# Second block of a two-block image network: the input's residual row first in a group on GpSimd, and the mix by 64-row column tiles

## Chip, cores and metric

The kernel runs on one core of a Trainium2 chip. The metric is the device time of one execution in microseconds, the median of several runs; the profile is of one further execution of the same program.

## What is computed

Two transformer blocks with windowed attention, one behind the other, on 32 images of 56 x 56 places with 96 features, in float32. The first block (windows of 7 x 7, shifted, 12 heads, cosine attention) is not touched. The second has windows of 8 x 8 and 6 heads of 16:

```python
xn = layernorm(x, g1, b1)                          # over the 96 features
windows = window_partition(xn, 8)                  # 64 tokens each
q, k, v = split(windows @ w_qkv + b_qkv)           # 6 heads of 16
attn = softmax(q / 4 @ k.T)
x = x + (attn @ v) @ w_proj + b_proj
h = gelu(layernorm(x, g2, b2) @ w_fc1 + b_fc1)     # 384 wide
return x + h @ w_fc2 + b_fc2
```

## The kernel before

The second block (plain_block) takes the 1568 windows in 196 groups of eight, that is four pairs of windows; a pair has 128 tokens (TT), one to a partition. Each engine runs its own list of steps once per group, and the steps of one pass belong to different groups: a step called with d works on group g + d. Every engine works strictly in the order of its list (the calls at the end of each body), waits on semaphores by name (did[...]), and 36 passes are written out in one turn of a loop (run_groups).

TensorE's list (lines 1324 to 1348): scores(0), turns of the exponentials, turn_mixed(-2), keys(1), queries(1), turn_x1(-3), mix(-1), values(1), project(-2), output(-4), turn_x(2), and the three hidden chunks of the MLP (-3) with turns between them. GpSimd's list (lines 1605 to 1612): power_x1(-3) and norm_x1(-3), the normalisation of the first residual x1, two instructions each; power_x(2) and norm_x(2), the same for the input; residual_x(1), which adds a constant row to the input into x_res; residual_x1(-3); then high_x(2) and low_x(2), which split the turned input that ScalarE copied out of PSUM (copy_x, line 1393) into two parts for the keys' and queries' products. norm_x feeds TensorE's turn_x, and norm_x1 feeds turn_x1.

SyncE's queue issues all DMAs, in one order per group n (lines 1191 to 1195): load(n) of the input into one of two buffers x_in, which waits until residual_x and norm_x have read group n - 2 from that buffer (lines 1170 and 1171); spread(n - 2), which puts the keys of a group, k_hat, into their heads' own columns, k_heads, for the scores (lines 1176 to 1180); store(n - 8) of the result.

mix (lines 1237 to 1246) multiplies the turned exponentials, probT, by the values of two heads, v_heads, for a group's four pairs and three pairs of heads. A matmul there has 32 tokens as its stationary columns, so four of them fill the 128 columns of the array side by side; they lie in four column tiles and write 32 PSUM partitions each. Moving are V = 34 columns. values, project and output use 64 stationary columns (HALF), two tiles side by side. The first block has a mix of its own (line 494) with tiles of 32 columns and 49 moving ones.

Of the kernel before, what the change touches and what calls it, by code (L numbers as in the profile page):

```python
# [42 lines left out]
HALF = 64  # L43
# [53 lines left out]
def bcast(ap, axis, count):  # L97

    dims = [list(d) for d in ap.ap]
    dims.insert(axis, [0, count])  # L100
    return bass.AP(ap.tensor, ap.offset, dims)
# [19 lines left out]
def exists(group, groups):  # L121
    return not isinstance(group, int) or 0 <= group < groups
# [838 lines left out]
def plain_block(nc, cfg, src, dst, par, const, psum):  # L961
# [6 lines left out]
    HP = heads // 2  # L968
    SC = heads * WIN
    BC = J * WIN  # L970
    TT = 2 * WIN
    QT = HALF + WIN
    V = 2 * D + 2
    ctx = ExitStack()
    with ctx:

        def sb(name, shape, dtype=F32):
            return ctx.enter_context(nc.sbuf_tensor(f'{cfg.name}_{name}', shape, dtype))
        did = {name: ctx.enter_context(nc.semaphore(f'{cfg.name}_{name}')) for name in STEPS}

        def upto(group, index=0, per=1):
            return count_for(group, index, per, groups)
# [4 lines left out]
        psO = psum['mixed']  # L987
# [29 lines left out]
        v_heads = sb('v_heads', [128, 2, WINDOWS, HP, V])  # L1017
# [3 lines left out]
        probT = sb('probT', [128, PAIRS, HP, QT])  # L1021
# [128 lines left out]
        def moved(g, parity):  # L1150
            return 0 if isinstance(g, int) and g < 0 else dma_total(parity, g // 2 + 1)
# [4 lines left out]
        with nc.Block() as block:  # L1156
# [48 lines left out]
            def _(pe):  # L1205

                def body(g, phase):

                    def parity(d):
                        return (phase + d) % 2  # L1210
# [26 lines left out]
                    def mix(d):  # L1237
                        if exists(g + d, groups):
                            pe.wait_ge(did['v_heads'], upto(g + d))
                            pe.wait_ge(did['probT'], upto(g + d, PAIRS - 1, PAIRS))  # L1240
                            pe.wait_ge(did['mixed'], upto(g + d - 1))
                            for p in range(PAIRS):
                                for hp in range(HP):
                                    for rows in range(0, TT, 32):
                                        last = nc.tensor.matmul(psO[rows:rows + 32, (p * HP + hp) * V:(p * HP + hp + 1) * V], probT[:, p, hp, rows:rows + 32], v_heads[:, parity(d), 2 * p + rows // HALF, hp, :], start=True, stop=True)  # L1245
                            last.then_inc(did['mixed_made'], 1)

                    def turn_mixed(d):
# [82 lines left out]
                    queries(1, B)  # L1331
                    turn_x1(-3)
                    mix(-1)
                    free(('k_hat', 1), ('hid', -4, 1, CHUNKS), ('x2', -5), ('v_heads', 0))
                    values(1, A)
# [203 lines left out]
            def _(pool):  # L1539

                def body(g, phase):

                    def parity(d):
                        return (phase + d) % 2

                    def residual_x(d):
                        if exists(g + d, groups):
                            pool.wait_ge(s_load[parity(d)], moved(g + d, parity(d)))
                            pool.wait_ge(did['x1'], upto(g + d - 4))
                            nc.gpsimd.tensor_tensor(x_res[:, (phase + d) % 4], x_in[:, parity(d)], bcast(res_row1[0:TT, :], 1, PAIRS), ALU.add).then_inc(did['x_res'], 1)  # L1550
# [10 lines left out]
                    def norm_x(d):  # L1561
                        if exists(g + d, groups):
                            pool.wait_ge(did['moments'], upto(g + d))
                            pool.wait_ge(did['x_turned'], upto(g + d - 1))
                            nc.gpsimd.tensor_tensor(x_norm[:, :, :], x_in[:, parity(d)], bcast(moments[:, :, 0], 2, DIM), ALU.subtract).then_inc(did['x_centred'], 1)
                            pool.wait_ge(did['x_centred'], upto(g + d))
                            pool.wait_ge(did['rstd'], upto(g + d))
                            nc.gpsimd.tensor_tensor(x_norm[:, :, :], x_norm[:, :, :], bcast(rstd[:, :], 2, DIM), ALU.mult).then_inc(did['x_norm'], 1)
# [12 lines left out]
                    def residual_x1(d):  # L1581
                        if exists(g + d, groups):
                            pool.wait_ge(did['x1'], upto(g + d))
                            pool.wait_ge(did['x2'], upto(g + d - 4))
                            nc.gpsimd.tensor_tensor(x1_res[:, (phase + d) % 4], x1[:, parity(d)], bcast(row_fc2[0:TT, :], 1, PAIRS), ALU.add).then_inc(did['x1_res'], 1)

                    def power_x1(d):
                        if exists(g + d, groups):
                            pool.wait_ge(did['moments2'], upto(g + d))
                            pool.wait_ge(did['rstd2'], upto(g + d - 1))  # L1590
                            nc.gpsimd.tensor_tensor(var_eps2[:, :], moments2[:, :, 1], epsilon[:, :], ALU.add).then_inc(did['var_eps2'], 1)
                            pool.wait_ge(did['var_eps2'], upto(g + d))
                            pool.wait_ge(did['x1_norm'], upto(g + d - 1))
                            nc.gpsimd.tensor_tensor(rstd2[:, :], var_eps2[:, :], half_power[:, :], ALU.pow).then_inc(did['rstd2'], 1)  # L1594

                    def norm_x1(d):
                        if exists(g + d, groups):
                            pool.wait_ge(did['moments2'], upto(g + d))
                            pool.wait_ge(did['x1_turned'], upto(g + d - 1))
                            nc.gpsimd.tensor_tensor(x1_norm[:, :, :], x1[:, parity(d)], bcast(moments2[:, :, 0], 2, DIM), ALU.subtract).then_inc(did['x1_centred'], 1)  # L1600
                            pool.wait_ge(did['x1_centred'], upto(g + d))
                            pool.wait_ge(did['rstd2'], upto(g + d))
                            nc.gpsimd.tensor_tensor(x1_norm[:, :, :], x1_norm[:, :, :], bcast(rstd2[:, :], 2, DIM), ALU.mult).then_inc(did['x1_norm'], 1)

                    power_x1(-3)
                    norm_x1(-3)
                    power_x(2)
                    norm_x(2)
                    residual_x(1)
                    residual_x1(-3)  # L1610
                    high_x(2)
                    low_x(2)
                run_groups(pool, groups, 36, body)
def two_blocks(nc, x, out, params, const):
    scratch = nc.dram_tensor("between_blocks", [IMAGES, SIDE, SIDE, DIM], F32, kind="Internal").ap()
# [78 lines left out]
```

## Time and profile before

| | before |
|---|---|
| time, median of 3 runs | 7286.8 us (7279.05 to 7288.39) |
| the profiled execution | 7294.14 us, its span 7292.3 us |
| busy TensorE matmul / weights | 95% / 74% of the span |
| busy VectorE / ScalarE / GpSimd | 82% / 84% / 73% |
| mean granted clock of TensorE | 0.988 of full speed |
| DMA, 16 engines | some 14% of their time |

The first block takes the span to about 4500 us, the second the rest. Busy shares are means over both. The profile lists for an instruction's line the busy time, the mean of one, the idle time of its engine just before it and what ended that idle time; "issue" there means that nothing the profile shows ended it.

### The profile page before, as it was taken

The numbers are of one execution on the slowest core, as the hardware profiler recorded it, in microseconds if no ns is written. First come the engines' busy times: TensorE is split into PE (matmuls) and PEld (weight loads), VectorE is DVE, ScalarE is ACT, GpSimd is POOL, SyncE is SP. The second block draws the span as 40 slices with busy tenths as digits, with TensorE's granted clock in tenths as the row PEclk, the third lists the DMA queues.
The fourth block names the chain that finished last, engine by engine and source line by source line (L and its number), as shares of the span: only waits on it lengthen the run. The fifth ranks groups of instructions, "written<-read, shape, count | busy, mean of one in ns | idle before, by whom it ended". The sixth has DMA issues, their size and how long they took to land. (4 is left out here: it accounts for less than half of the span.)

```text
span 7292.3 us, 343768 instructions
## 1 busy us (share of the span) xinstructions
PE 6893.7 (95%) x127358; PEld 5365.7 (74%) x127358; DVE 5951.8 (82%) x12726; ACT 6132.2 (84%) x11052; POOL 5293.3 (73%) x5958
## 2 busy tenths in 40 slices
PE   6999999999999999999999995999999998999998
PEld 4777777777777777777777774777777777777777
DVE  5888888888888888888888884777777777777776
ACT  5999999999999999999999994777777777777777
POOL 3777777777777777777777775776676676776765
PEclk9999999999999999999999997999999999999999
DMA  0111111111111111111111111111111111111111
GB/s 21 29 30 30 30 30 30 29 29 30 30 29 30 30 29 31 29 28 31 30 30 30 29 28 26 44 46 45 43 45 46 45 46 43 45 46 45 46 45 40
DMA packets 367729, 254.62 MB, mean 35 GB/s; under 512 B 271816, under 2 KB 347336, under 8 KB 366152
## 3 DMA queue, kind: packets, MB, share of 16 engines
q1 hardware_dynamic: 366154, 233.04, 12.4%
q8 instruction: 1060, 17.37, 1.0%
q14 instruction: 515, 4.22, 0.2%
HBM read 78.64 MB, written 77.07 MB: 21 GB/s over the span
## 5 line engine op out<-in xcount | busy, mean ns | idle before, releaser
L880 POOL TENSOR_TENSOR swin_score<-swin_score,swin_top 113x588 f32<-113x588 f32 x1024 | 1204.3, 1176 | 740.6 <-DVE swin_top L752 740.1
L623 ACT ACTIVATE swin_probT<-swin_ps_probs 128x339 f32<-128x339 f32 x2048 | 924.6, 451 | 196.9 <-PE swin_ps_probs L480 176.9
L480 PE MATMUL swin_ps_probs<-swin_ident,swin_prob 113*128 113x113 f32 x6144 | 991.6, 270 | 7.1 <-ACT swin_probT L623 7.1
L480 PEld LDWEIGHTS swin_ps_probs<-swin_ident,swin_prob 113*128 113x128 f32 x6144 | 668.1, 141 | 354.8 <-issue 321.3
L747 DVE TENSOR_TENSOR swin_score<-swin_ps_scores,swin_bias_tab 113x588 f32<-113x588 f32 x1024 | 777.6, 759 | 173.5 <-PE swin_ps_scores L470 172.3
L752 DVE TENSOR_REDUCE swin_top<-swin_score 113x12 f32<-113x588 f32 x1024 | 769.2, 751 | 0.2
L1574 POOL TENSOR_TENSOR plain_xT_high<-plain_xT,plain_one 96x512 fp32r<-96x512 f32 x196 | 203.5, 1038 | 765.0 <-ACT plain_xT L1398 765.0
L629 ACT ACTIVATE swin_prob<-swin_score 113x588 f32<-113x588 f32 x1024 | 719.2, 702 | 5.8 <-POOL swin_score L880 2.9
L783 DVE SCALAR_TENSOR_TENSOR swin_x<-swin_y,swin_y_rstd,swin_x_res 98x96 f32<-98x96 f32 x1024 | 604.1, 647 | 0.8 <-POOL swin_y_rstd L898 0.7
L1441 DVE TENSOR_REDUCE plain_top<-plain_ps_scores 128x6 f32<-128x384 f32 x784 | 429.9, 548 | 192.8 <-PE plain_ps_scores L1233 192.8
L494 PEld LDWEIGHTS swin_ps_mixed<-swin_probT,swin_v_heads 128*32 128x32 f32 x24576 | 422.4, 109 | 223.8 <-issue 145.8
L470 PE MATMUL swin_ps_scores<-swin_k_heads,swin_q_hat 32*64 32x196 f32 (+1 forms) x12288 | 577.7, 347 | 4.8 <-DVE swin_score L747 4.8
L563 PE MATMUL swin_ps_dense<-swin_w_fc,swin_hid 128*98 128x96 f32 x6144 | 575.9, 250 | 1.2 <-ACT swin_hid L700 1.2
L494 PE MATMUL swin_ps_mixed<-swin_probT,swin_v_heads 128*32 128x49 f32 x24576 | 563.0, 210 | 3.0 <-DVE swin_mixedT L760 1.3
L563 PEld LDWEIGHTS swin_ps_dense<-swin_w_fc,swin_hid 128*98 128x98 f32 x6144 | 557.9, 167 | 1.5 <-ACT swin_hid L700 1.5
L1305 PE MATMUL plain_ps_dense<-plain_w_fc,plain_hid 128*64 128x96 f32 x9408 | 446.0, 252 | 71.5 <-ACT plain_v_heads L1390 70.2
L1305 PEld LDWEIGHTS plain_ps_dense<-plain_w_fc,plain_hid 128*64 128x64 f32 x9408 | 409.6, 140 | 105.9 <-ACT plain_v_heads L1390 102.7
L1369 ACT ACTIVATE plain_prob<-plain_score 128x384 f32<-128x384 f32 x784 | 389.0, 520 | 109.0 <-DVE plain_score L1443 102.3
L1363 ACT ACTIVATE plain_probT<-plain_ps_probs 128x384 f32<-128x384 f32 x784 | 383.3, 489 | 112.8 <-PE plain_ps_probs L1262 99.5
L886 POOL TENSOR_TENSOR swin_x_res<-swin_x_in,swin_res_row 98x384 f32<-98x384 f32 x256 | 256.4, 1001 | 290.7 <-DVE swin_x L783 235.2
L1375 ACT ACTIVATE plain_hid<-plain_ps_dense,plain_b_fc 128x512 f32<-128x512 f32 x588 | 404.5, 688 | 71.0 <-PE plain_ps_dense L1215 51.7
L1443 DVE TENSOR_TENSOR plain_score<-plain_ps_scores,plain_top 128x384 f32<-128x384 f32 x784 | 437.1, 558 | 26.9
(191 smaller groups left out, 20517.7 us busy)
## 6 DMA issues: line engine op xcount, KB each, us to landing
swin_k_heads<-swin_k_hat SPq DMA_DIRECT2D x1024, 36.8 KB
plain_x_in<-between_blocks SPq DMA_DIRECT2D x784, 48.0 KB, 2.3
plain_k_heads<-plain_k_hat SPq DMA_DIRECT2D x392, 96.0 KB, 2.1
out_dram<-plain_x SPq DMA_DIRECT2D x784, 48.0 KB
swin_x_in<-in_x SPq DMA_DIRECT2D x224, 136.5 KB
between_blocks<-swin_x SPq DMA_DIRECT2D x224, 136.5 KB
swin_x_in<-in_x SPq DMA_DIRECT2D x224, 19.5 KB
between_blocks<-swin_x SPq DMA_DIRECT2D x224, 19.5 KB
```

What stands on the lines that cost most here:

```text
L470: last = nc.tensor.matmul(psS[half * HALF:half * HALF + rows, band, 0:BC], q_hat[part, parity(d), w * WIN:w * WIN + rows], k_heads[part, p ...
L480: last = nc.tensor.transpose(psP[:, n * QT:(n + 1) * QT], prob[0:QT, p, 2 * hp:2 * hp + 2, :].rearrange('p h k -> p (h k)'), ident[0:QT, 0 ...
L494: last = nc.tensor.matmul(psO[32 * band:32 * band + 32, first:first + WIN], v_heads[:, (phase + d) % 4, 2 * p + half, band, n, :], probT[: ...
L563: last = nc.tensor.matmul(psM[0:TT, bank, p * DIM:(p + 1) * DIM], hid[:, c, p * TT:(p + 1) * TT], w_fc2[:, c, :], start=c == 0, stop=c == ...
L623: nc.scalar.activation(to, psP[:, 0:3 * QT], ACT.Copy).then_inc(did['probT'], 1)
L629: nc.scalar.activation(prob[0:QT, p, :, 0:WIN], score[0:QT, p % 2, :].rearrange('p (h k) -> p h k', k=WIN), ACT.Exp).then_inc(did['prob'], 1)
L747: nc.vector.tensor_tensor(score[0:QT, p % 2, :].rearrange('p (b n) -> p b n', b=BANDS), psS[0:QT, :, 0:BC], kind, ALU.add).then_inc(did['s ...
L752: nc.vector.tensor_reduce(top[0:QT, p % 2, :], score[0:QT, p % 2, :].rearrange('p (h k) -> p h k', k=WIN), AX.X, ALU.max).then_inc(did['to ...
L783: last = nc.vector.scalar_tensor_tensor(x1[:, p, :], y[:, p, :], y_rstd[:, p:p + 1], x_res[:, (phase + d) % 4, p, :], ALU.mult, ALU.add)
L880: nc.gpsimd.tensor_tensor(view, view, bcast(top[0:QT, p % 2, :], 2, WIN), ALU.subtract).then_inc(did['shifted'], 1)
L1305: last = nc.tensor.matmul(psM[rows:rows + HALF, bank, p * DIM:(p + 1) * DIM], hid[:, c, p * TT + rows:p * TT + rows + HALF], w_fc2[:, c, : ...
L1443: nc.vector.tensor_tensor(shifted, from_psum, bcast(greatest, 3, WIN), ALU.subtract).then_inc(did['shifted'], 1)
```

## The change

GpSimd's residual_x(1) becomes the first call of the group's list instead of the fifth. In the mix the loop over the 128 token rows of a pair goes in steps of 64 (HALF) instead of 32, so that a group has 48 matmuls with 64 stationary columns in place of 96 with 32; what they compute is the same.

```diff
                             for p in range(PAIRS):
                                 for hp in range(HP):
-                                    for rows in range(0, TT, 32):
-                                        last = nc.tensor.matmul(psO[rows:rows + 32, (p * HP + hp) * V:(p * HP + hp + 1) * V], probT[:, p, hp, rows:rows + 32], v_heads[:, parity(d), 2 * p + rows // HALF, hp, :], start=True, stop=True)
+                                    for rows in range(0, TT, HALF):
+                                        last = nc.tensor.matmul(psO[rows:rows + HALF, (p * HP + hp) * V:(p * HP + hp + 1) * V], probT[:, p, hp, rows:rows + HALF], v_heads[:, parity(d), 2 * p + rows // HALF, hp, :], start=True, stop=True)
                             last.then_inc(did['mixed_made'], 1)
@@
+                    residual_x(1)
                     power_x1(-3)
                     norm_x1(-3)
                     power_x(2)
                     norm_x(2)
-                    residual_x(1)
                     residual_x1(-3)
                     high_x(2)
                     low_x(2)
```

## Rows read from the trace of the kernel before

**Rows 1.** Groups by line, 4628.13 to 7121.66 us: xcount | busy us, mean ns | idle before

```profile
L1305 PE MATMUL plain_ps_dense<-plain_w_fc,plain_hid 128*64 128x96 f32 x8448 | 400.3, 252 | 65.4 <-ACT plain_v_heads L1390 65.3
...
L1282 PE MATMUL plain_ps_dense<-plain_w_qkv,plain_xT 128*64 128x48 f32 x5632 | 208.9, 224 | 34.6 <-issue 34.6
...
L1245 PE MATMUL plain_ps_mixed<-plain_v_heads,plain_probT 128*32 128x34 f32 x16896 | 182.5, 198 | 0.0
...
L1591 POOL TENSOR_TENSOR plain_var_eps<-plain_moments,plain_epsilon 128x4 f32<-128x4 f32 x176 | 35.3, 200 | 6.9 <-issue 6.9
```

**Rows 2.** Who waited for whom, same stretch: us in total, times, longest us

```profile
PE plain_ps_scores L1233 <- DMA plain_k_heads<-plain_k_hat: 63.8, 114, 1.7
...
PE plain_ps_dense L1282 <- issue: 34.6, 34, 1.8
...
PE plain_ps_scores L1233 <- issue: 13.4, 4, 3.7
PE plain_ps_dense L1290 <- issue: 13.0, 19, 1.2
```

**Rows 3.** The DMA queue's own waits, same stretch

```profile
SPq L1174 <- POOL plain_x_res L1550: 676.7, 176, 8.5
```

**Rows 4.** The chain that ended last, 5980 to 6040 us: start us, us, what

```profile
5990.09 1.01 POOL plain_x_res L1550
...
5996.11 2.11 DMA plain_k_heads<-plain_k_hat
...
5998.34 1.12 PE plain_ps_scores L1233 x48
```

**Rows 5.** Instructions in order of time, TensorE's scores near 7220 us: start us, us

```profile
7217.99 1.12 PE L1233 MATMUL plain_ps_scores<-plain_k_heads,plain_q_hat 32*64 32x128 f32 x48
...
7231.30 1.12 PE L1233 MATMUL plain_ps_scores<-plain_k_heads,plain_q_hat 32*64 32x128 f32 x48
```

**Rows 6.** Instructions in order of time, one group near 5970 us

```profile
5966.65 0.64 PE L1313 MATMUL plain_ps_turn<-plain_ident,plain_x_norm 128*96 128x128 f32 x4
...
5969.12 1.28 POOL L1579 TENSOR_TENSOR plain_xT_low<-plain_xT,plain_xT_high 96x512 fp32r<-96x512 f32 x1
...
5972.54 0.83 POOL L1603 TENSOR_TENSOR plain_x_norm<-plain_x_norm,plain_rstd 128x384 f32<-128x384 f32 x1
...
5974.60 0.60 PE L1321 MATMUL plain_ps_turn<-plain_ident,plain_x_norm 128*96 128x128 f32 x4
5974.93 0.74 DVE L1454 TENSOR_SCALAR plain_k_hat<-plain_ps_dense,plain_b_qk 96x512 f32<-96x512 f32 x1
...
5975.13 1.03 PE L1245 MATMUL plain_ps_mixed<-plain_v_heads,plain_probT 128*32 128x34 f32 x96
...
5976.10 1.14 PE L1282 MATMUL plain_ps_dense<-plain_w_qkv,plain_xT 128*64 128x48 f32 x32
...
5976.28 1.00 POOL L1550 TENSOR_TENSOR plain_x_res<-plain_x_in,plain_res_row 128x384 f32<-128x384 f32 x1
...
5977.07 0.85 PE L1290 MATMUL plain_ps_dense<-plain_w_proj,plain_mixedT 96*64 96x96 f32 x16
5977.24 1.00 POOL L1585 TENSOR_TENSOR plain_x_res<-plain_x,plain_row_fc 128x384 f32<-128x384 f32 x1
5977.28 0.99 ACT L1390 ACTIVATE plain_v_heads<-plain_ps_dense 64x384 f32<-64x384 f32 x2 [1.23 <-PE plain_ps_dense L1282]
...
5978.33 2.20 PE L1305 MATMUL plain_ps_dense<-plain_w_fc,plain_hid 128*64 128x96 f32 x48 [0.42 <-ACT plain_v_heads L1390]
...
5980.46 0.64 PE L1313 MATMUL plain_ps_turn<-plain_ident,plain_x_norm 128*96 128x128 f32 x4
```

**Rows 7.** Instructions in order of time, the first block's mix

```profile
3003.54 0.55 PE L494 MATMUL swin_ps_mixed<-swin_probT,swin_v_heads 128*32 128x49 f32 x24
```

**Rows 8.** Instructions in order of time, TensorE, values near 4928 us

```profile
4928.01 0.32 PE L1282 MATMUL plain_ps_dense<-plain_w_qkv,plain_xT 128*64 128x48 f32 x4 [1.33 <-issue]
```

**Rows 9.** Instructions in order of time, TensorE, scores near 5107 us

```profile
5106.70 2.00 PE L1233 MATMUL plain_ps_scores<-plain_k_heads,plain_q_hat 32*64 32x128 f32 x48 [3.39 <-issue]
```

## Prediction

> **What bounds the kernel now.** I read the page first, and its busy shares mislead: TensorE is counted busy nearly throughout, but its matmuls overlap in that count, so it doesn't say who waits. The change touches the second block alone, so the second view is the groups of instructions in one long stretch of it, 4628.13 to 7121.66 us: power_x1 of line 1591 runs once a group and 176 times there [rows 1], so a group takes 2493.5 / 176 = **14.17 us**. The third view, who waited for whom in that stretch [rows 2], is to be read by asking which waits stand on TensorE. There are three. It waits 63.8 us at the scores for the keys' DMA, in 114 of 176 groups (0.36 us a group); 34.6 + 13.0 = 47.6 us inside the values and the projection, put down to "issue", that is to nothing the profile shows (0.27 us a group, 53 cases); and 13.4 us at the scores in four cases, also "issue".
>
> Why the keys are late is seen in the DMA queue's own waits: the load of line 1174 waits 676.7 us for residual_x on GpSimd [rows 3], and the queue is in order: the spread of a group's keys stands behind that load. The chain [rows 4] tells one round of it: residual_x starts at 5990.09, the keys' DMA follows at 5996.11 and lands 2.11 us later, and the scores start at 5998.34, at once. So residual_x, which stands ninth on GpSimd behind eight normalising instructions, holds up a DMA that has nothing to do with it. Without any wait at the scores TensorE goes round in 7231.30 - 7217.99 = 13.31 us [rows 5].
>
> **The move of residual_x.** It adds and removes no work: one instruction of GpSimd, and the load's four DMAs, come earlier. GpSimd then does it right after low_x. In the group of [rows 6] low_x ends at 5969.12 + 1.28 = 5970.40, so residual_x would end near 5971.4 in place of 5977.28, 5.9 us earlier. Its own waits (an input loaded a group ago, an x1 four groups old) are long met. The load's other wait, x_norm of the same group, was met a group before. The queue then issues its four loads (some 4.9 us in the chain, from 5991.1 to the keys' DMA at 5996.11) until about 5976.3; the spread, next behind them, needs k_hat, which ends at 5974.93 + 0.74 = 5975.67, so it is not held; with the 2.2 us from the DMA's start to the scores the keys are ready near 5978.5, and the scores after this group don't start before 5984. This wait (63.8 us) goes altogether, with some 5 us to spare; the stores behind the spread go earlier too and nobody waits for them. VectorE's statistics also get their input earlier, which is worth nothing, since VectorE is not the bound.
>
> What is late next? Everything that residual_x is moved past on GpSimd comes one instruction later: power_x1, norm_x1, power_x and norm_x. One place costs 5977.24 - 5976.28 = 0.96 us [rows 6]. norm_x ends where residual_x starts now, 5976.28, over 4 us before the turn that reads it (5980.46), and bears it. norm_x1 is different, for it lies on a ring that closes **within one group**: turn_x on TensorE, copy on ScalarE, high_x, low_x, power_x1, norm_x1 on GpSimd, turn_x1 on TensorE, then mix, values, projection, MLP output, and turn_x again. In [rows 6]: turn_x starts at 5966.65 and norm_x1 ends at 5972.54 + 0.83 = 5973.37, **6.72**. turn_x1 starts at 5974.60, 1.23 us later, so this ring has slack now. From turn_x1 to the next turn_x is 5980.46 - 5974.60 = **5.86**. When TensorE waits for GpSimd, it needs a little to start; the nearest row is its wait for ScalarE's values (5977.28 + 0.99 to 5978.33: 0.06 us), and its first weights must still be loaded, so I take **0.10** (bounds 0.05 and 0.25, both estimates around that row). With residual_x in it the ring is 6.72 + 0.96 + 0.10 + 5.86 = 13.64, more than TensorE's own 13.31: the wait moves from the scores to turn_x1.
>
> **The mix.** 96 matmuls of 32 output rows become 48 of 64. The array's columns are all used either way: four column tiles with 24 rounds before, two tiles with 24 rounds after. So the rounds stay 24, and the question is what a round costs. Mix: a row of 96 takes 1.03 us [rows 6], of which the last matmul alone is 0.20 [rows 1] and the offset of its companions 0.02, so (1.03 - 0.22) / 23 = 0.0352 us a round, for 32 weight columns and 34 moving columns, 66 in all. Values, already 64 wide: (1.14 - 0.23) / 15 = 0.0607 for 64 + 48 = 112. MLP output: (2.20 - 0.26) / 23 = 0.0843 for 64 + 96 = 160 [rows 1, 6]. From values to output a column costs 0.00049 us; going down by 32 + 14 columns from values gives 0.038, against 0.0352 measured, and the first block's mix, 32 + 49 = 81 columns in 8 rounds of three, measures (0.55 - 0.22) / 7 = 0.047 against 0.0455 [rows 7]. So a round costs its weight columns **plus** its moving columns, whatever the number of tiles. The new round of 64 + 34 columns is 0.0607 - 14 x 0.00049 = **0.0538**: wider tiles with as many rounds are slower. The block: 24 x 0.0538 = 1.29, against 5976.10 - 5975.13 = 0.97 now. Of the 0.97 the rounds are 0.845, and 0.125 is lost where the tiling changes from 32 to 64; between values and projection, both 64 wide, nothing is lost (16 x 0.0607 = 0.97 = 5977.07 - 5976.10). The new mix is followed by its own tiling, so that loss is out of the 1.29 already, and the values' first round should start at pace: I take **+0.28 us** a group, a little under 1.29 - 0.97 = 0.32. Bounds: 0 (the wider weights hide) and +0.45.
>
> All of it is on the ring: 13.64 + 0.28 = **13.92**. TensorE alone would be 13.31 + 0.28 = 13.59, so it waits 0.33 us a group at turn_x1.
>
> **The instruction waits.** The mix issues 192 instructions (weights and matmuls) in 0.97 us, the densest place in the block; the waits put down to "issue" stand right behind it, in the values or the projection. [rows 8] shows one: 1.33 us of nothing before the values' last four matmuls. The profile doesn't name a cause; that the instructions themselves arrive too late is my reading. After the change the 192 instructions from the mix's start reach to the end of the projection, 1.27 + 0.97 + 0.85 = 3.1 us in place of 0.97 [rows 6], and the 2.1 us between are more than the longest of these waits, 1.8 [rows 2]. I take nine tenths of the 0.27 us to go (bounds: none and all).
>
> **The sum.** Ring 13.92; left of the instruction waits 0.03; the four long waits at the scores, 13.4 us over 176 groups, 0.08, stay, for they lie outside the mix; behind each the scores take 2.00 us in place of 1.12 [rows 4, 9], and the steps behind them are slow too, an estimate of 2 us each time, 0.05; GpSimd's own issue waits, 6.9 us, 0.04 [rows 1]. Together 14.12 us, against 14.17: 0.05 x 196 groups = 10 us less. The first block is untouched. Against the profiled execution (span 7292.3, its time 7294.1) that is some 7284; this execution lies 7 us above the median of the runs, 7286.8, so against the median it is **7277 us**. Two gains (0.36 and 0.24) meet two losses (a new wait of 0.33, and 0.28), and little is left.
>
> **Rivals.**
> The instruction waits stay (the slower side). If they come from the transfers that share the DMA engines and not from the mix's density, their full 0.27 stays on a ring that now has no slack: 14.12 - 0.03 + 0.27 = 14.36, 0.19 x 196 = 37 us more than now, **7324**. For it: no row names their cause. Against it: all 53 stand within the two steps behind the mix. It turns the sign once more than about a third of the 0.27 remains (0.03 + 0.05 = 0.08).
> The narrow round has a floor: 34 columns cost as much as the values' 48, 0.0607 a round. Then the block is 24 x 0.0607 = 1.46, the mix +0.45 us in place of +0.28 (by the same allowance of 0.04), and 0.17 x 196 = 33 us are added: **7310**. Against it: at 32 rows the rounds of 34 and of 49 columns differ (0.035 and 0.047). The Trainium skill's page TensorEngine Tiling (Array Packing), section Instruction Overhead, speaks for this rival: a matmul with few moving columns takes as long as one with about 60. By that rule the time would be the 7310; the trace's two 32-row rounds, both below 60 columns and unlike, speak against it.
> The wider mix is free: its weights load behind the other tile's matmuls and only the moving columns count. Then the ring is 13.64 and the group 13.84: 0.33 x 196 = 65 us less, **7222**. Against it: the 32- and 64-row rounds above fall on one line only if weight columns count. A ring that is shorter than I think (GpSimd's instructions overlapping more) goes the same way, in part.
> The move does nothing: the load is held by something else and the keys stay late. No row shows such a wait; then the wait at the scores stays, the mix is still slower, and the time is within some 10 us of now.
>
> **How the numbers follow.** 0.2% is 14.6 us, about what a measurement of this kernel can tell from no change. Forecast 0.46, 7262 to 7290 by its own terms (mix +0.22 to +0.32, some of the start's bounds): of it 0.20 faster, 0.26 same. Wider mix free or ring shorter 0.20, all faster. Floor 0.12: 0.05 same, 0.07 slower. Instruction waits stay 0.17: 0.04 same, 0.13 slower. Move without effect 0.05: 0.02, 0.02, 0.01. Faster 0.42, same 0.37, slower 0.21. The range 7240 to 7318 leaves out the far parts of the free mix and of the staying waits.
>
> **What would show it.** In the profile after: the load no longer waits for residual_x and the scores' wait for the keys' DMA is gone (the move works); a new wait of TensorE at turn_x1 for norm_x1 of line 1603, some 0.3 us in most groups (the ring); a mix row of 48 with 1.4 to 1.5 us in place of 1.03, the values starting 1.25 to 1.3 us behind it (the rounds); "issue" at the values and projection under 8 us in the same stretch. If the wait at turn_x1 is missing, the ring is shorter than I made it and the time lower; if the mix's start to the values' is under 1.1, the round's rule is wrong; if "issue" stays at 40 us or more, the time is above 7300.

## Result: 0.24% slower, and the profile after

The changed kernel takes **7300.6 us** (median of 15 runs, 7293.95 to 7303.28) beside 7282.2 us for the kernel before in the same comparison (15 runs, 7271.78 to 7290.35): ratio 1.0024, 95% interval 1.0016 to 1.0032. The prediction was 7277 us with faster as the likeliest sign; the sign was wrong, the time lies in the range. The profiled execution took 7302.08 us (span 7300.2), 1.5 above its median; that of before, 7294.14, lay 12 above the longer series' median.

Who waited for whom in the changed kernel, 4628.13 to 7121.66 us (total, times, longest), as in [rows 2] of before: first TensorE's matmuls, then its weight loads, then the DMA queue.

```profile
PE plain_ps_dense L1305 <- ACT plain_v_heads L1390: 73.0, 176, 0.4
PE plain_ps_probs L1262 <- ACT plain_probT L1363: 40.1, 176, 0.2
PE plain_ps_scores L1233 <- issue: 13.2, 4, 3.5
...
PEld plain_ps_turn L1321 <- POOL plain_x_norm L1603: 82.7, 172, 0.6
...
SPq L1174 <- POOL plain_x_res L1550: 615.9, 176, 6.2
```

The wait of the scores for the keys' DMA (63.8 us in [rows 2]) is gone, and so is every wait put down to "issue" at the values and the projection (34.6 and 13.0). In their place the weights of turn_x1 wait for norm_x1 in 172 of 176 groups. The queue's load still waits for residual_x nearly as long as in [rows 3], but from a point so early that nobody behind it is late.

The groups by line in the same stretch: xcount | busy us, mean ns | idle before (answers [rows 1]).

```profile
L1305 PE MATMUL plain_ps_dense<-plain_w_fc,plain_hid 128*64 128x96 f32 x8446 | 387.3, 248 | 73.0 <-ACT plain_v_heads L1390 73.0
...
L1245 PE MATMUL plain_ps_mixed<-plain_v_heads,plain_probT 128*64 128x34 f32 x8448 | 280.5, 225 | 0.0
...
L1282 PE MATMUL plain_ps_dense<-plain_w_qkv,plain_xT 128*64 128x48 f32 x5632 | 196.8, 223 | 0.0
...
L1550 POOL TENSOR_TENSOR plain_x_res<-plain_x_in,plain_res_row 128x384 f32<-128x384 f32 x176 | 175.0, 994 | 7.4 <-issue 7.4
...
L1591 POOL TENSOR_TENSOR plain_var_eps<-plain_moments,plain_epsilon 128x4 f32<-128x4 f32 x176 | 34.9, 198 | 0.0
```

Again 176 groups. That count resolves only 14.17 / 176 = 0.08 us; the starts of turn_x do better. From its first to its last in the stretch a group takes 14.17 us before (4637.53 to 7116.77 us, 175 groups) and **14.18** after (4640.72 to 7107.81, 174 groups). Over the whole block (4477.29 to 7227.58 us before, 4479.33 to 7234.27 after, 195 groups) it is 14.104 and 14.128: less in both, since the block's first groups are short (the first 10.11 us).

One group in order of time (start us, us; answers [rows 6]):

```profile
5999.92 0.64 PE L1313 MATMUL plain_ps_turn<-plain_ident,plain_x_norm 128*96 128x128 f32 x4
...
6003.63 0.99 POOL L1550 TENSOR_TENSOR plain_x_res<-plain_x_in,plain_res_row 128x384 f32<-128x384 f32 x1
...
6006.76 0.82 POOL L1603 TENSOR_TENSOR plain_x_norm<-plain_x_norm,plain_rstd 128x384 f32<-128x384 f32 x1
6007.64 0.39 PEld L1321 LDWEIGHTS plain_ps_turn<-plain_ident,plain_x_norm 128*96 128x96 f32 x4 [0.48 <-POOL plain_x_norm L1603]
6007.64 0.64 PE L1321 MATMUL plain_ps_turn<-plain_ident,plain_x_norm 128*96 128x128 f32 x4
...
6008.21 1.59 PE L1245 MATMUL plain_ps_mixed<-plain_v_heads,plain_probT 128*64 128x34 f32 x48
...
6009.63 1.12 PE L1282 MATMUL plain_ps_dense<-plain_w_qkv,plain_xT 128*64 128x48 f32 x32
...
6010.58 0.85 PE L1290 MATMUL plain_ps_dense<-plain_w_proj,plain_mixedT 96*64 96x96 f32 x16
...
6013.97 0.64 PE L1313 MATMUL plain_ps_turn<-plain_ident,plain_x_norm 128*96 128x128 f32 x4
```

turn_x to turn_x1 takes 6007.64 - 5999.92 = 7.72 us, turn_x1 to the next turn_x 6.33: a ring of 14.05 us. norm_x1 ends at 6007.58 and turn_x1 starts 0.06 later. From the mix's start to the values' start are 1.42 us for 24 rounds, 0.059 us each; the values then take 0.95 for 16 rounds, 0.059 each too. A round of 34 moving columns costs what one of 48 costs: that is the rival of the floor. The rest of this document calls it a stall when TensorE's matmuls of the mix, the values or the projection wait for "issue".

### The profile page after: what moved, and what is told of

Read it like the earlier page. It is cut to its first block and busy times, and to the rows that moved or that the text cites. A ratio compares the mean times of both kernels' runs of the same rounds, so it can differ in the third digit from the quotient of the medians.

```text
span 7300.2 us, 324942 instructions
## 1 busy us (share of the span) xinstructions
PE 7002.5 (96%) x117950; PEld 5412.0 (74%) x117950; DVE 5923.6 (81%) x12726; ACT 6131.9 (84%) x11052; POOL 5287.5 (72%) x5958
## 5 line engine op out<-in xcount | busy, mean ns | idle before, releaser
L1390 ACT ACTIVATE plain_v_heads<-plain_ps_dense 64x384 f32<-64x384 f32 x392 | 192.0, 490 | 377.0 <-PE plain_ps_dense L1282 374.7
L1262 PEld LDWEIGHTS plain_ps_probs<-plain_ident,plain_prob 128*128 128x128 f32 x2352 | 262.6, 142 | 278.9 <-issue 252.2
L1262 PE MATMUL plain_ps_probs<-plain_ident,plain_prob 128*128 128x128 f32 x2352 | 411.8, 284 | 57.3 <-ACT plain_probT L1363 54.0
```

The lines of the kernel that those rows point to most:

```text
L1262: last = nc.tensor.transpose(psP[:, hp * QT:(hp + 1) * QT], prob[0:QT, p, 2 * hp:2 * hp + 2, :].rearrange('p h k -> p (h k)'), ident[0:QT, ...
```

## Experiments

Two theories of the size of the loss. A: at 64 weight columns a round costs the same up to at least 48 moving columns (the larger of the two numbers decides). B: weight columns plus moving columns, as predicted. Beside it two questions on the waits: is the new one the ring's, and do the "issue" waits come from the mix's density? (In the texts of the first four experiments the letters A, B and C stand for other theories, which the first of them tells.)

| kernel | residual_x | mix | us, median | ratio, 95% interval |
|---|---|---|---|---|
| before | old place | 32 rows | 7282.2 | 1 |
| after | first | 64 rows | 7300.6 | 1.0024 (1.0016 to 1.0032) |
| row_first_only | first | 32 | 7287.4 | 1.0017 (1.0008 to 1.0026) |
| mix64_only | old place | 64 | 7280.0 | 1.0006 (0.9997 to 1.0015) |
| row_middle_mix32 | behind norm_x1 | 32 | 7219.4 | 0.9925 (0.9911 to 0.9939) |
| row_middle_mix64 | behind norm_x1 | 64 | 7253.9 | 0.9969 (0.9958 to 0.9980) |
| mix64_17col | first | 64, halves of 17 columns | 7576.7, one run | |
| mix32_17col | behind norm_x1 | 32, halves of 17 columns | 7876.3, one run | |
| turn_after_mix | behind norm_x1 | 32, ahead of turn_x1 | 7254.8 | 0.9962 (0.9950 to 0.9974) |
| mix_split | behind norm_x1 | 32, in two halves | **7189.8** | 0.9872 (0.9857 to 0.9886) |
| row_first_split | first | 32, in two halves | **7189.3** | 0.9869 (0.9854 to 0.9884) |
| split_only | old place | 32, in two halves | 7256.5 | 0.9961 (0.9947 to 0.9974) |

The kernel before ran beside each set: 7275.1 us beside the first four of the experiments, 7282.6 beside the next four, 7285.3 beside the last two; the ratios go by these.

### One part alone: row_first_only and mix64_only

```diff
 # row_first_only: before, and
+                    residual_x(1)
                     power_x1(-3)
                     norm_x1(-3)
                     power_x(2)
                     norm_x(2)
-                    residual_x(1)
 # mix64_only: before, and (with rows + HALF for rows + 32 in the matmul's line, as in the change)
-                                    for rows in range(0, TT, 32):
+                                    for rows in range(0, TT, HALF):
```

> residual_x first on GpSimd, the mix as before (96 matmuls of 32 rows). Theory A (after the change a ring of one group through GpSimd sets the pace; the mix's wider rounds cost 0.43 us a group on it; the instruction waits behind the mix come from its density): the ring is 14.05 - 0.43 = 13.6 us, but the instruction waits come back in full on it, so the time is within 10 us of the kernel before; TensorE waits at turn_x1 in most groups, issue waits at values and projection are 40 to 55 us again. Theory B (the new place of residual_x alone is the loss, the mix is neutral): about 18 us slower than before. Theory C (the wider mix is the whole loss, the move a clean gain): 50 us faster or more.

> The mix by 64 rows, residual_x in its old place. Theory A: the load still waits for residual_x; the ring through the DMA queue takes two groups and both hold a mix, so a group is 13.6 + 0.43 = 14.05 us and a little for uneven transfers, the issue waits are gone: 0 to 10 us slower than before, scores wait for the keys' DMA, no wait at turn_x1. Theory B: as before, within 5 us. Theory C: over 15 us slower.

Waits of row_first_only, then of mix64_only, same stretch:

```profile
PE plain_ps_dense L1282 <- issue: 32.7, 29, 1.8
PE plain_ps_dense L1290 <- issue: 13.2, 19, 1.0
...
PEld plain_ps_turn L1321 <- POOL plain_x_norm L1603: 83.2, 172, 0.6
```

```profile
PE plain_ps_scores L1233 <- DMA plain_k_heads<-plain_k_hat: 26.1, 68, 1.0
PE plain_ps_scores L1233 <- issue: 12.5, 4, 3.5
```

Each part brings its own loss and its own gain. The move alone removes the keys' wait and makes the wait at turn_x1, whatever the mix; the wide mix alone removes all "issue" waits at the values and the projection. Gains and losses nearly cancel in both: row_first_only is 12 us slower than the kernel before, a little outside theory A's 10 us, and mix64_only 5 us, which its interval can't tell from none. C, which wants 50 us less, is out; B's 18 us more lie within the first one's interval (6 to 19). What speaks for A are the waits, 45.9 us at the values and the projection in row_first_only (40 to 55 expected), and the next two kernels. One detail I had not expected: behind a turn_x1 that waited, the narrow mix too starts the values late.

```profile
5993.57 1.19 PE L1245 MATMUL plain_ps_mixed<-plain_v_heads,plain_probT 128*32 128x34 f32 x96
5994.70 1.14 PE L1282 MATMUL plain_ps_dense<-plain_w_qkv,plain_xT 128*64 128x48 f32 x32
```

In this row_first_only timeline the step from the mix's start to the values' start is 5994.70 - 5993.57 = 1.13 us, not 0.97 as in [rows 6]. Why, no run tells.

### The move without the ring: row_middle_mix32 and row_middle_mix64

```diff
 # row_middle_mix32: before, and (row_middle_mix64: after, with the same order)
                     power_x1(-3)
                     norm_x1(-3)
+                    residual_x(1)
                     power_x(2)
                     norm_x(2)
-                    residual_x(1)
```

> residual_x third, between norm_x1 and power_x, the mix as before. Theory A: residual_x still comes 3 us earlier than before, enough to free the keys, and norm_x1 is not delayed, so neither ring binds and TensorE alone does: 13.3 us a group and the instruction waits, 13.75 to 13.85 with all, 60 to 80 us faster than before; no wait at the scores for the keys, none at turn_x1. Theory B (the place of residual_x gives nothing): within 15 us of before. Theory C: as row_first_only.

> residual_x third, the mix by 64 rows. Theory A: TensorE alone, 13.3 + 0.43 = 13.75 us and the loop's ends, 13.85 without instruction waits: 45 to 65 us faster than before, a few us to 20 slower than row_middle_mix32 (0.43 paid, some 0.34 of instruction waits and slow clock saved). Theory B: as the changed kernel, some 18 us slower than before. If the mix's wider rounds were hidden by something, it would be faster than row_middle_mix32 by the 0.3 us a group of the instruction waits, 60 us.

Behind norm_x1 the residual row is off the ring and still early enough for the keys. Neither kernel shows a wait at the scores for the DMA or at turn_x1. What stays in row_middle_mix32 is "issue":

```profile
PE plain_ps_dense L1282 <- issue: 25.9, 26, 1.6
...
PE plain_ps_dense L1290 <- issue: 11.6, 20, 1.1
```

Timelines, two scores without a wait between them (row_middle_mix32), and two mixes (row_middle_mix64):

```profile
5976.22 1.12 PE L1233 MATMUL plain_ps_scores<-plain_k_heads,plain_q_hat 32*64 32x128 f32 x48
...
5989.61 1.12 PE L1233 MATMUL plain_ps_scores<-plain_k_heads,plain_q_hat 32*64 32x128 f32 x48
```

```profile
5969.47 1.59 PE L1245 MATMUL plain_ps_mixed<-plain_v_heads,plain_probT 128*64 128x34 f32 x48
5970.89 1.12 PE L1282 MATMUL plain_ps_dense<-plain_w_qkv,plain_xT 128*64 128x48 f32 x32
...
5983.30 1.59 PE L1245 MATMUL plain_ps_mixed<-plain_v_heads,plain_probT 128*64 128x34 f32 x48
```

TensorE alone goes round in 13.39 us with the narrow mix and in 13.83 with the wide one: the wide mix costs **0.44 us a group** where nothing else is in the way. I had said 0.28, with 0.45 as the upper bound.

Both kernels are faster than before, as theory A says and B not, but by less than expected: by 56 us in place of 60 to 80 and by 21 in place of 45 to 65, and the wide mix loses 34 us to the narrow one, not 20 at most. The expectation took 13.3 us for TensorE's round where 13.39 is measured, and 0.34 us a group for the stalls that the wide mix saves; in row_middle_mix32 they take (25.9 + 11.6) / 181 groups = 0.21.

### The price of a round: mix64_17col and mix32_17col

```diff
 # mix64_17col: after, and (mix32_17col: the same on row_middle_mix32)
-                                    for rows in range(0, TT, HALF):
-                                        last = nc.tensor.matmul(psO[rows:rows + HALF, (p * HP + hp) * V:...], ..., v_heads[..., hp, :], ...)
+                                    for c in range(0, V, V // 2):
+                                        for rows in range(0, TT, HALF):
+                                            last = nc.tensor.matmul(psO[rows:rows + HALF, (p * HP + hp) * V + c:...], ..., v_heads[..., hp, c:c + V // 2], ...)
```

> On the changed kernel: each matmul of the mix is split into two of 17 moving columns, so 96 matmuls with 64 stationary columns, 48 rounds of two, the same result. Theory A (a round lasts as long as the larger of its weight columns and its moving columns asks; at 64 weight columns both 34 and 48 moving columns took 58.4 ns a round): 17 moving columns save nothing, the rounds stay at about 58 ns and the mix, start to the values' start, goes from 1.42 us to 48 x 0.0584 = 2.80 us and a little, 2.8 to 2.9; the group gets some 1.4 us longer, the kernel some 270 us. Theory B (weight columns plus moving columns, as predicted, with another size): a round of 64 + 17 columns is some 9 to 10 ns shorter than one of 64 + 34, 48 to 50 ns, and the mix takes 2.3 to 2.4 us. On the waits put down to issue: if they come with many instructions in a short time, 192 instructions in 2.8 us are as thin as the values' and no such wait returns at the values and the projection (under 5 us in 4628 to 7121); if they come with the mere number of instructions in a group, 48 to 60 us of them are back.

> On the kernel with residual_x between norm_x1 and power_x and the mix by 32 rows: each matmul of the mix is split into two of 17 moving columns, 192 matmuls with 32 stationary columns, 48 rounds of four, the same result. Theory A (the larger of weight columns and moving columns): 34 moving columns are above 32, so a round of 35.1 ns falls only to what 32 columns ask, 29 to 35 ns: the mix takes 1.4 to 1.7 us, start to the values' start, in place of 0.97. Theory B (the sum of both): 32 + 17 columns give some 27 ns, 1.3 us. On the waits put down to issue: if density makes them, 384 instructions in 1.4 us at the same density bring as many or more of them than in the kernel that it is built on (26 at the values and 20 at the projection), and some inside the mix itself; if they come from elsewhere they stay in number where they are.

TensorE's timeline of mix64_17col, then of mix32_17col:

```profile
5970.09 2.98 PE L1246 MATMUL plain_ps_mixed<-plain_v_heads,plain_probT 128*64 128x17 f32 x96
5972.91 1.12 PE L1283 MATMUL plain_ps_dense<-plain_w_qkv,plain_xT 128*64 128x48 f32 x32
```

```profile
5980.78 1.14 PE L1246 MATMUL plain_ps_mixed<-plain_v_heads,plain_probT 128*32 128x17 f32 x113
5982.90 0.86 PE L1246 MATMUL plain_ps_mixed<-plain_v_heads,plain_probT 128*32 128x17 f32 x79 [0.98 <-issue]
```

With 64 weight columns 48 rounds take 5972.91 - 5970.09 = 2.82 us, 0.0588 each: half the moving columns, the same price. B, which asked 2.3 to 2.4 us, is out. With 32 weight columns the 113 matmuls before the stall are 28 rounds; less the last matmul's 0.19 us (line mean 186 ns) they take (1.14 - 0.19) / 28 = 0.034 us, as A says (0.029 to 0.035) and not 0.027. The rounds measured so far:

| weight columns | moving columns | us a round |
|---|---|---|
| 32 | 17 / 34 / 49 (three tiles) | 0.034 / 0.035 / 0.047 |
| 64 | 17 / 34 / 48 / 96 | 0.059 / 0.059 / 0.059 / 0.084 |

In these seven a round costs about 0.9 to 1.1 ns for each column of the larger of the two numbers; the two of 17 columns were forecast by that rule, the others were known before it. The Trainium skill's page TensorEngine Tiling (Array Packing), section Instruction Overhead, has one floor, near 60 moving columns, for the latency of a matmul. For the pace of the rounds the trace agrees at 64 weight columns (17, 34 and 48 alike) and not at 32, where 34 and 49 differ (0.035 and 0.047).

The waits in mix32_17col:

```profile
PE plain_ps_mixed L1246 <- issue: 167.9, 93, 2.5
PE plain_ps_dense L1283 <- issue: 73.2, 40, 2.7
...
PE plain_ps_dense L1291 <- issue: 17.4, 16, 1.6
```

384 instructions at the density of the narrow mix bring 149 stalls, nearly two thirds of them in the mix itself; with them it takes 3.2 us in the mean from its start to the values' start, where 1.4 to 1.7 were expected without. 192 in 2.82 us (mix64_17col) bring none. Not the number in a group but the density counts.

What comes late, the same traces tell. The profile has a DMA queue of instructions; its row (packets, MB, share of the DMA engines) in the kernel before, the changed kernel and mix32_17col:

```profile
q8 instruction: 1060, 17.37, 1.0%
```

```profile
q8 instruction: 989, 16.20, 1.0%
```

```profile
q8 instruction: 1211, 19.84, 1.1%
```

The packets are of 16 KiB, and their number goes with TensorE's instructions: the wide mix has 96 x 196 = 18816 of them less and 71 packets less, mix32_17col 37632 more and 151 packets more. All 53 stalls of the kernel before in 4628 to 7121 us end 1.2 to 1.5 us after such a packet has landed, all 46 of row_middle_mix32 1.2 to 1.6 and all 149 of mix32_17col 1.2 to 1.7; of moments taken at random in the kernel before the middle 80% lie 0.6 to 7.2 us behind the last landing. So TensorE waits for its own instructions there, as the prediction read it. The stalls also come back in the same groups 36 later, in each turn of the loop: in the kernel before in groups 3, 39, 75, 111 and 147, in 10, 46, 82, 118 and 154, every third or fourth group in all.

### Thinning the narrow mix: turn_after_mix and mix_split

```diff
 # turn_after_mix: row_middle_mix32, and
-                    turn_x1(-3)
                     mix(-1)
+                    turn_x1(-3)
 # mix_split: row_middle_mix32, and (mix takes a list of pairs)
                     keys(1, A)
+                    mix(-1, (0, 1))
                     turn_probs(-1, 3)
@@
                     turn_x1(-3)
-                    mix(-1)
+                    mix(-1, (2, 3))
```

> On the kernel with residual_x between norm_x1 and power_x and the mix by 32 rows (7219.4, ratio 0.9925): turn_x1(-3) is called behind mix(-1) in place of ahead of it, nothing else. Density theory: the turn's few long instructions lie between the mix's 192 short ones and the values, so the instructions behind the mix have some 0.5 us more to arrive, and the waits put down to issue at the values and the projection (25.9 us in 26 and 11.6 in 20) fall, to some 20 us together or move to the turn; that is worth 5 to 20 us of the kernel. GpSimd gets 1 us more until turn_x1 needs norm_x1. Against it: copies of turn_x1 on ScalarE come 1 us later, and the MLP's first chunk may wait for them; and the tiling changes at the mix's both ends, from 64 in the keys to 32 and back to 128, and again to 64, which may cost 0.1 us a group, 20 us. I expect 7205 to 7235, ratio 0.990 to 0.9945. Rival (the waits have nothing to do with the mix): they stay at 37 us, and the time is that of the kernel it is built on or above.

> On the kernel with residual_x between norm_x1 and power_x and the mix by 32 rows (7219.4, ratio 0.9925): the mix is done in two halves, pairs 0 and 1 behind keys(1) and ahead of the turn of the exponentials, pairs 2 and 3 at the old place. Density theory: the 192 short instructions come as 96 and 96 with slower work between them, and the waits put down to issue at the values and the projection (37.5 us together in 4628 to 7121) fall below 10 us: 0.2 us a group, some 35 to 40 us of the kernel. Behind the keys TensorE waits some 0.17 us for ScalarE's probT of line 1400 or so now; the half mix lies in that place and hides it, up to 30 us more. Against both: two more changes of the tiling, 0.1 us each, 20 to 40 us. I expect 7170 to 7225, the middle 7195, ratio 0.985 to 0.993. Rival (the number of instructions in a group makes the waits): they stay, and the time is above 7220 by the tiling changes, 7225 to 7260.

Waits of turn_after_mix, then all that TensorE's matmuls wait for in mix_split:

```profile
PE plain_ps_dense L1282 <- issue: 20.6, 24, 1.4
...
PE plain_ps_dense L1290 <- issue: 11.8, 19, 1.1
```

```profile
PE plain_ps_dense L1306 <- ACT plain_v_heads L1392: 76.0, 183, 0.4
PE plain_ps_probs L1263 <- ACT plain_probT L1365: 41.0, 183, 0.2
PE plain_ps_scores L1233 <- issue: 12.3, 4, 3.1
```

turn_after_mix missed: four long turns are too little between the mix and the values (32.4 us of stalls in place of 37.5), and the kernel is some 0.4% (27 us) slower than the one it is built on. The timelines, from the queries' last product to the values, first of turn_after_mix, then of row_middle_mix32, show where:

```profile
5975.55 0.40 PE L1215 MATMUL plain_ps_dense<-plain_xT_high,plain_w_qk_low 96*96 96x512 f32 x1
5975.88 1.03 PE L1245 MATMUL plain_ps_mixed<-plain_v_heads,plain_probT 128*32 128x34 f32 x96
...
5977.42 1.40 PE L1282 MATMUL plain_ps_dense<-plain_w_qkv,plain_xT 128*64 128x48 f32 x31
```

```profile
5979.78 0.39 PE L1215 MATMUL plain_ps_dense<-plain_xT_high,plain_w_qk_low 96*96 96x512 f32 x1
...
5981.50 1.14 PE L1282 MATMUL plain_ps_dense<-plain_w_qkv,plain_xT 128*64 128x48 f32 x32
```

The same work takes 1.87 us in place of 1.72. The order has one more change of tiling, since the turns, which use 96 stationary columns, now lie between the mix and the values; the mix starts 0.33 us behind the queries' last product, where turn_x1 starts 0.23 us behind it. The median group is 0.14 us longer (13.54 and 13.40), and 0.14 x 196 = 27 us is the whole loss. That the change of tiling makes it is argued from the order; no run has that change alone.

mix_split is what the density theory says: with 96 and 96 instructions apart, no stall is left, and 183 groups fit into the stretch. Each half still has the dense pace (12 rounds in 0.56 us), so it is the length of the dense row that counts. Its timeline:

```profile
5971.75 0.63 PE L1245 MATMUL plain_ps_mixed<-plain_v_heads,plain_probT 128*32 128x34 f32 x48
...
5973.39 0.60 PE L1322 MATMUL plain_ps_turn<-plain_ident,plain_x_norm 128*96 128x128 f32 x4
5973.92 0.63 PE L1245 MATMUL plain_ps_mixed<-plain_v_heads,plain_probT 128*32 128x34 f32 x48
5974.48 1.14 PE L1283 MATMUL plain_ps_dense<-plain_w_qkv,plain_xT 128*64 128x48 f32 x32
...
5985.23 0.63 PE L1245 MATMUL plain_ps_mixed<-plain_v_heads,plain_probT 128*32 128x34 f32 x48
```

A group takes 5985.23 - 5971.75 = 13.48 us, 0.09 more than 13.39 for two more changes of tiling (what starts behind the keys' last product comes 0.32 us later, where it was 0.41 in row_middle_mix32, so part of their cost is hidden), and the stalls' 0.2 us are saved. It beats both kernels.

### The ring and the keys each by itself: row_first_split and split_only

They are mix_split with residual_x first, as in the change, and with residual_x in its old place.

> On the changed kernel: the mix by 32 rows again, in two halves (pairs 0 and 1 behind keys(1), pairs 2 and 3 at the old place); residual_x stays first on GpSimd. This measures the ring through GpSimd by itself, without the wide mix and without the waits put down to issue. Ring theory, from the changed kernel's trace: of its 14.05 us a group 6.33 lie between turn_x1 and the next turn_x and 7.72 between turn_x and turn_x1. With half of the mix taken out of the first part it is 5.45 (as in the kernel with the split mix), so the ring needs 7.72 + 5.45 = 13.17 us, less than the 13.49 that TensorE needs by itself there: the wait of turn_x1 for norm_x1 (82.7 us) goes, and the time is within 10 us of the kernel with the split mix and residual_x in the middle (7190), ratio 0.986 to 0.990. Rival (the place of residual_x costs GpSimd's chain more than the ring says, or the wait is not the ring's): a wait at turn_x1 of 0.2 to 0.4 us a group stays, and the time is 40 to 80 us above that, 7230 to 7270.

> On the kernel before, with residual_x in its old place: only the mix in two halves, by 32 rows. Theory: the waits put down to issue at the values and the projection (47.6 us in 4628 to 7121) go, and the wait of the scores for the keys' DMA, whose cause is the place of residual_x, stays and grows, since TensorE no longer loses time elsewhere: residual_x to the scores 8.25 us, the scores to turn_x some 9.7, turn_x to residual_x 9.63, together 27.6 us for two groups, 13.8 a group against TensorE's own 13.49. So some 0.3 us a group at the scores, 50 us in the stretch, and a group of 13.8 to 13.95 in the mean with the four long waits: 7225 to 7260, ratio 0.992 to 0.997. Rival (the keys' wait is only a consequence of the issue waits ahead of it): it falls below 15 us in the stretch and the time comes to that of the split mix with residual_x in the middle, 7190 to 7205.

In row_first_split neither the matmuls nor the weights wait at turn_x1 or at the scores for the keys; the remaining waits are those of mix_split (75.7, 41.0 and 12.5 us), and the ratio is the same within its interval. So the first place on GpSimd costs nothing once the ring, 13.17 us, is shorter than TensorE's 13.48: the wait of 82.7 us in the changed kernel is the ring's. In split_only the scores wait again:

```profile
PE plain_ps_scores L1233 <- DMA plain_k_heads<-plain_k_hat: 51.7, 98, 1.3
```

51.7 us and 7256.5 are as expected (50; 7225 to 7260): the keys' wait comes from the place of residual_x, not from the stalls ahead of it. With the mix split, the move of residual_x is thus worth 7256.5 - 7189.3 = 67 us; in the changed kernel the ring and the wide mix took it back.

## Why the prediction was wrong

**The move, right.** The wait for the keys went altogether. Only one mark that I named for it was wrong: the load's wait for residual_x stays (615.9 us), since the queue gets there earlier.

**The ring, right.** turn_x to turn_x1: forecast 6.72 + 0.96 + 0.10 = 7.78, measured 7.72. Where TensorE waits now was forecast, and row_first_split shows that it is this ring. Its other part, turn_x1 to turn_x, came out at 6.33 in place of 5.86 + 0.28 = 6.14: too short by 0.19, of which the mix is 0.17 (1.42 in place of 1.25), the later start of the mix behind a turn that waited 0.04 (0.57 from turn_x1 to the mix, 0.53 in [rows 6]), the values -0.02. TensorE's own round I took too short: the 13.31 of [rows 5] lies at the very end of the block, and without a stall it is 13.39 (row_middle_mix32) and 13.83 with the wide mix. So the ring costs 14.05 - 13.83 = 0.22 us a group, 43 us, and not 0.33; between the changed kernel and row_middle_mix64, which is without the ring's wait, lie 0.0055 of the time, 40 us. The sum doesn't need that term.

**The round's price, the step that failed.** "So a round costs its weight columns plus its moving columns" gave 0.0538; it is 0.059, and the mix costs 0.45 us a group more in place of 0.28: 0.17 x 196 = 33 us, the largest error of the sum. The line went through 48 and 96 moving columns at 64 weight columns and was drawn on down to 34, where no row lay; that it also met two rounds at 32 weight columns was chance, for there both have more moving columns than weight columns, and the larger-of-two rule fits them as well. My argument against the floor (those two rounds differ) was the same mistake: they say nothing of 34 columns beside 64. The values, [rows 6], were the nearest row at the same width, and their price unchanged would have been the better forecast. The bound of +0.45 just held.

**The instruction waits, right.** Nine tenths were to go; at the values and the projection all went. Their cause is shown: the dense row of the mix, behind which TensorE's instructions come late. One gain with them I had put at nothing: behind seven of the 53 stalls TensorE's granted clock fell to 1.2 GHz, the lower of its two levels. It stood there 47.8 us of the stretch before, and 23.9 after, then only about the four long waits at the scores.

**The sum.** The forecast 14.12 us a group belongs to the stretch, and there it is 14.18. The ring lacked 0.13 (14.05 in place of 13.92), and the round's price alone made 0.17 of it. Over the ring 0.13 are left, where I had put 0.20: four groups of 18.8 to 19.9 us hold all of it, 0.08 for the long waits at the scores and 0.05 for the slow steps behind them, both as forecast. The 0.03 left of the instruction waits did not come, and GpSimd's own issue waits, 0.04, were counted twice: each ends 1 to 2 us ahead of one of the long waits (the first pair before at 5104.81 and 5106.70 us) and lies in the same four groups. So 0.07 too much there hid half of what the ring lacked, and the sum looks better than its terms.

A group was to lose 0.05 us and gained 0.01: 0.06 x 196 = 12 us. Another 2 come from the block's first groups, 2 from the block's later start (4479.33 and 4477.29), which the change doesn't touch, and about 1 from the end. The rest is the anchor: I took the profiled execution as 7 us above the median, the profile after lies 1.5 above, so 5.5 more. Together some 23 us, from 7277 to 7300.6. The sign has a second part: the profiled execution of the kernel before lay 12 us above its longer median, not 7, so between the two profiled executions are 8 us and between the medians 18. Which of its waits were longer than usual in that execution, no run tells.

With the price of the values, the rival gave 7310. The sign hung on 0.05 us a group, and I gave that rival 0.12 where it was the nearest row's own reading.

## What to carry over

When a ring closes on one engine, put a moved step behind the link that is waited for, not ahead of it: two calls further down the same move is worth 0.75% (row_middle_mix32) in place of a loss of 0.17% (row_first_only). Price a new matmul shape by the row of the same tile width, and don't draw a line beyond the shapes measured; a wider tile with as many rounds is no saving. Two gains that meet two losses leave a small rest: try each part alone before they are sent together.

## Not expected of the hardware

Rounds with 64 weight columns go no faster below 48 moving columns (0.059 us at 17, 34 and 48). TensorE runs out of instructions behind short ones in a dense row: 192 in 0.97 us bring 46 to 53 stalls at the values and the projection in some 180 groups, up to 1.8 us long, each ending 1.2 to 1.7 us after a packet of the instruction queue; the same number in two halves brings none. A change of the tiling costs some 0.1 us (0.33 us from the queries' last product to a mix of 32 columns, 0.23 to a turn).
